# The place weights of a deformable convolution, kept place first and token second in SBUF

## What was changed

`lane` held token first and x second, as the matmuls leave it in PSUM, so the lookup's moving operand took every 32nd element, 128 bytes apart. It now holds x first and 128 tokens second. The lookup reads 128 elements that lie side by side. The turn is made in the eviction, whose input pattern takes 32 times 15 elements 128 bytes apart in PSUM and whose output pattern writes runs of 15 elements, 512 bytes apart from run to run. The number of instructions and their order stay; the last chunk evicts 8 tokens and not 9, since only 128 are used.

```diff
-        lane = part(STEPS * SLOTS * W)
+        lane = part(W * P).rearrange("p (x q) -> p x q", x=W)
...
-        lane3 = lane.rearrange("p (q w) -> p q w", w=W)
...
                 if c == 0 and u > 0:
                     a.wait_ge(*lk_t.done("lk", u - 1))
-                n = SLOTS * W
-                a.activation(lane[:, t0 * n:t1 * n], S1[(u * len(CHUNKS) + c) % 3][:, 0:(t1 - t0) * n], ACT.Copy)\
+                q0, q1 = t0 * SLOTS, min(t1 * SLOTS, P)
+                a.activation(lane[:, :, q0:q1],
+                             S1[(u * len(CHUNKS) + c) % 3][:, 0:(q1 - q0) * W].rearrange("p (q x) -> p x q", x=W),
+                             ACT.Copy)\
                     .then_inc(*ev_s.step(f"c{c}"))
...
                 for x_ in range(W):
-                    ins = pe.matmul(LK[:, (u % 4) * P:(u % 4 + 1) * P], vblk[s][:, x_, :], lane3[:, 0:P, x_],
+                    ins = pe.matmul(LK[:, (u % 4) * P:(u % 4 + 1) * P], vblk[s][:, x_, :], lane[:, x_, :],
                                     start=(x_ == 0), stop=(x_ == W - 1))
```

## What the kernel has to compute

```python
v = (x @ v_w + v_b).reshape(b_, h_, w_, G, C)            # G, C, K = 8, 32, 9
deform = (deform + prior) * sigmoid(scale) * MAX_SCALE   # K places (px, py) for each token and group
samp = gather(y0, x0) * (wy0 * wx0)[..., None] + gather(y0, x0 + 1) * (wy0 * wx1)[..., None] \
     + gather(y0 + 1, x0) * (wy1 * wx0)[..., None] + gather(y0 + 1, x0 + 1) * (wy1 * wx1)[..., None]
out = einsum('bhwgkc,bhwgk->bhwgc', samp, weights)       # then out @ out_w + out_b
```

## Baseline

| what | value |
|---|---|
| time, median of 3 runs | 2471.07 us (2468.38 to 2472.14) |
| the profiled execution | 2471.13 us, span 2469.3 us |
| busy share of PE, PEld, DVE, ACT | 88%, 82%, 44%, 48% |
| chain that ended last, by engine | PE 66%, ACT 21%, DVE 4%, issue 4% |
| chain that ended last, by line | L1228 37%, L1216 11%, L997 7%, L986 5%, L978 3% |
| window 1013.90 to 1028.00 us, a lookup | PE busy 14.10 us, ACT 0.00, DVE 3.29; granted clock 0.88 |
| window 1000.00 to 1013.80 us, before it | PE busy 10.63 us, ACT 12.80, DVE 9.69; granted clock 1.00 |
| L1143, a PSUM eviction in the attention stage, writes in runs of 16 | 575 ns mean for 128x512 |

### Profiler output for the unedited kernel

The page is one execution under the profiler, slowest core; times in us unless marked ns, Lnnn a source line. Parts: engine busy times, 40 slices in busy tenths (PEclk is TensorE's granted clock), DMA queues, the critical chain, the costliest instruction groups (busy, mean ns, idle before and its releaser), DMA issues.

```text
span 2469.3 us, 34337 instructions
## 1 busy us (share of the span) xinstructions
PE 2171.3 (88%) x13728; PEld 2026.3 (82%) x13728; DVE 1095.2 (44%) x1791; ACT 1173.2 (48%) x2430; POOL 152.2 (6%) x150
## 2 busy tenths in 40 slices
PE   4999999998999999899999989999967788778666
PEld 2999999988899998889999888999846677677555
DVE  5453343554344355433444533343125555546235
ACT  2554544544455455444545544454333566556232
POOL 1000000000010000001000000100010400101124
PEclk7899999998999999899999989999979799889678
DMA  5700000000000000000000000000041211212130
GB/s 104 214 7 5 12 1 1 1 16 5 5 20 1 1 1 16 5 5 19 1 1 9 1 1 1 7 1 1 10 123 41 72 42 52 60 39 74 41 107 28
DMA packets 129762, 70.98 MB, mean 29 GB/s; under 512 B 53682, under 2 KB 121849, under 8 KB 129604
## 3 DMA queue, kind: packets, MB, share of 16 engines
q1 hardware_dynamic: 124740, 58.86, 9.0%
q0 software_dynamic: 4864, 9.93, 1.2%
HBM read 40.76 MB, written 29.21 MB: 28 GB/s over the span
## 4 chain that ended last, share of the span: by engine, by line
PE 66%; ACT 21%; DVE 4%; issue 4%; POOL 1%; DMA 1%; POOLq 0%; ACTq 0%; DVEq 0%
PE LK L1228 37%; PE S L1216 11%; ACT arena L997 7%; ACT arena L986 5%; ACT arena L978 3%; PE S L1321 3%; PE RT L1405 2%; ACT arena L982 2%; PE S L1378 2%; PE PX L1334 1%; PE S L1397 1%; PE LK L1397 1%; ACT arena L1136 1%; PE OF L1334 1%; PE VX L1366 1%
## 5 line engine op out<-in xcount | busy, mean ns | idle before, releaser
L1228 PE MATMUL LK<-arena 128*128 128x128 f32 x4096 | 916.5, 398 | 26.5 <-ACT arena L997 25.2
L1228 PEld LDWEIGHTS LK<-arena 128*128 128x128 f32 x4096 | 844.0, 217 | 84.2 <-ACT arena L997 36.1
L654 DVE TENSOR_TENSOR arena<-arena 108x2560 f32<-108x2560 f32 (+1 forms) x128 | 386.9, 3023 | 880.6 <-PE S L1216 880.2
L1216 PEld LDWEIGHTS S<-arena 108*128 108x128 f32 x5504 | 639.5, 194 | 14.1 <-DMA b<-in_L_ffn_b 10.2
L1216 PE MATMUL S<-arena 108*128 108x96 f32 x5504 | 640.1, 277 | 11.8 <-DMA b<-in_L_ffn_b 10.0
L1008 ACT ACTIVATE arena<-LK 128x128 f32<-128x128 f32 x64 | 17.8, 278 | 797.2 <-PE LK L1228 797.2
L997 ACT ACTIVATE arena<-S 128x480 f32<-128x480 f32 (+1 forms) x576 | 323.3, 563 | 73.1 <-PE S L1216 73.0
L986 ACT ACTIVATE arena<-arena,small 108x640 f32<-108x640 f32 (+1 forms) x384 | 324.8, 893 | 0.0
L638 DVE TENSOR_TENSOR arena<-small,PX 108x1280 f32<-108x1280 f32 (+1 forms) x128 | 197.0, 1580 | 0.0
L528 POOL DMA_INDIRECT xbuf<-pay,slots x64 | 63.0, 984 | 2059.9 <-DVE pay L738 1716.4
L978 ACT ACTIVATE arena<-arena 108x1280 f32<-108x1280 f32 (+1 forms) x128 | 172.8, 1350 | 11.9 <-DVE arena L638 11.9
(11 more groups left out here) (204 smaller groups left out, 1947.7 us busy)
## 6 DMA issues: line engine op xcount, KB each, us to landing
arena<-vpad SPq DMA_DIRECT2D x320, 40.0 KB
xbuf<-first_row SPq DMA_DIRECT2D x1, 5330.0 KB, 29.8
arena<-xbuf SPq DMA_DIRECT2D x8, 650.0 KB, 8.8
vdr<-arena SPq DMA_DIRECT2D x32, 128.0 KB, 1.7
arena<-vdr SPq DMA_DIRECT2D x32, 128.0 KB, 3.0
xbuf<-first_row SPq DMA_DIRECT2D x1, 2706.0 KB, 25.6
arena<-xbuf SPq DMA_DIRECT2D x8, 330.0 KB, 6.0
ybuf<-arena SPq DMA_DIRECT2D x8, 320.0 KB, 2.5
```

Source lines behind the costliest of these rows:

```text
L654: v.tensor_tensor(left[h][0:ROWS, 0:b - a, :, :], apart[h][0:ROWS, 1, 0:b - a, :].unsqueeze(2).to_broadcast([ROWS, b - a, GS, H]), wm[0:RO ...
L1216: ins = pe.matmul(S1[k % 3][:, (t - t0) * n:(t - t0 + 1) * n], left[h][0:ROWS, t - a, :, :].rearrange("p g y -> p (g y)"), right[h][0:ROWS ...
L1228: ins = pe.matmul(LK[:, (u % 4) * P:(u % 4 + 1) * P], vblk[s][:, x_, :], lane3[:, 0:P, x_], start=(x_ == 0), stop=(x_ == W - 1))
```

## On the chip

Run time went down by 16.7%.

The kernel takes 2057.56 us (median of 4 runs, 2056.78 to 2059.45) where it took 2470.03 us (4 runs, 2468.38 to 2472.14). The ratio is 0.8331, with a 95% interval of 0.8316 to 0.8345: 412.5 us less. The profiled execution took 2057.52 us.

What follows compares the result with a forecast made beforehand. The prediction took TensorE's lookups and ScalarE's evictions, in turns, to bound the kernel. Saving 397 us on lookups, nearly all reaching the end, gave 2074 us, with at most 32 us lost on evictions; forecast 2075 us, range 2035 to 2180 us.

Steps and rivals of the forecast that it cites:

- The lookup is on the path that sets the end: Deformable stage: the 32 lookup matmuls and ScalarE's evictions both lie on the path, so nearly all the saving reaches the end.
- The period: Deformable stage: about 30 us (1013.88 to 1044.01), repeated 64 times, with TensorE and ScalarE taking turns.
- The pitch of a contiguous matmul record: Lookup: 125 ns a record when contiguous against 221 strided; 64 records take 8.0 us, saving 6.2 us each.
- its other case: Lookup: 2045 us if its pitch comes down to the first matmuls' 116 ns a record.
- 397 us: Lookup: total saving forecast from contiguous reads, 6.2 us for each of 64 lookups.
- The turned eviction: ScalarE's eviction, 563 ns, nine times a unit: writes in runs of 15 free, PSUM reads at most a tenth, 32 us.
- The way to slower: Eviction: scattered PSUM reads make each 2.5 times as long, 1.4 us, adding 485 us, giving 2559 us; slower had chance 0.05.

## Afterwards

### Why the prediction was right

The forecast was 2075 us in a range of 2035 to 2180 us; 2057.56 us was measured. The main cause is the one it named: the lookup's moving operand was read 128 bytes apart, which made its matmuls take twice their time. A lookup of 32 matmuls went from 14.32 to 7.41 us where the clock was full, 64 of them lost 416.8 us of TensorE's busy time, and the span lost 413.6 us. With the contiguous lookup and the old eviction the kernel took 2052.5 us; with the turned eviction and the old lookup 2472.03 us. Nothing else in the change carries any gain.

- **The lookup is on the path that sets the end.** Right. A plain unit, one that routes no tokens, shrank by 6.9 us, just what its lookup lost. The period was misread, though: 30 us, with TensorE and ScalarE in turns, is what the 12 units take that also route tokens. In the other 52, mostly 26.0 us long, TensorE alone was the limit, busy for 25.95 of 26.05 us in the one shown.
- **The pitch of a contiguous matmul record.** It was put at 125 ns, from 16 records in another stage, and 8.0 us a lookup. It is 7410 / 64 = 116 ns at the full clock, a size that the forecast gave only as its other case (2045 us; by its own terms the sum comes to 2041). The old lookup was put at 14.16 us, from a unit that routes, and takes 14.32 in the others. With 6.9 us for each of 64 lookups, 442 us, the time would have been 2029 us, just under the range.
- **The clock.** The forecast did not price it. The strided lookup took 14.2 to 14.3 us whatever clock was granted; the contiguous one takes 7.41 us at the full clock and 8.6 to 10.1 us in the 12 units that route tokens, where TensorE idles over 3 us first and the clock granted during the lookup is 0.71 to 0.85. That gave back 499.7 - 64 x 7.41 = 25 us. It made up for more than half of what the sum had too little, so that 397 us came out near the 412.5 measured. That the two misses had opposite signs was luck.
- **The turned eviction.** At most a tenth, 32 us, was expected; 12 ns on 563 were measured, and 5 us of the time. With the first matmul making the turn the eviction reads PSUM in order and still takes 574 ns, so the reads 128 bytes apart cost nothing here.
- **The way to slower.** It asked for evictions of 1.4 us from scattered reads of PSUM. No run has them. The cost exists on the other side: with each element written 512 bytes behind the last, an eviction takes 971 ns and the kernel 2272.03 us, 214 us more than the changed one for 222 us of added eviction time. In size the forecast was right that eviction time is paid nearly in full. Of how it is paid it had one part: TensorE waited 70 us more in front of the lookups, and the lookups themselves took 60 us more, 49 of 64 above 8.0 us, at a lower granted clock (0.81 in most).

What then sets the time? In plain units it is TensorE, busy for 18.54 of 19.15 us. With four of ScalarE's activations moved into the lookup these units stayed at 19.15 us. In units that also route tokens it is ScalarE's queue: with its copies for the routing moved ahead of three activations for the next unit, TensorE waited 17.5 us for the copies instead of 46.3, and the kernel took 2010.58 us.

### What to carry to other kernels

Compare the pitch of a long run of matmuls with that of others of the same type and width; where it is about double at full clock, look at how far apart the moving operand's elements lie. Let another engine make the turn, and choose the side: here the evictions took PSUM reads 128 bytes apart and writes in runs of 15 for 12 ns, and single scattered writes cost 408 ns. Here the matmuls that were held up by their reads took no longer at a lowered clock, and the mended ones do. So once such matmuls are mended, the idle stretches in front of them can cost twice, and the order of work on the engine that it waits for is worth a look.

### What the runs showed of the hardware

- f32 matmuls of 128 columns nearly kept their pitch with the elements of the moving operand 8 bytes apart (7.52 us for 64 records, against 7.41 at 4 bytes) and took double at 16, 32, 124 and 128 bytes (14.32 to 15.18 us).
- The strided lookup hardly cares for TensorE's clock: 14.32 us where 1.00 was granted and 14.15 to 14.24 us in the units that route tokens, where 0.79 to 0.91 was granted during it. At the lower clock (0.53 granted over the stretch) a contiguous matmul of this width costs 3.67 us for 16 records, 229 ns, as much as the strided one at 14.32 / 64 = 224 ns. Reading 128 bytes apart costs about what half the clock (1.2 for 2.4 GHz) does, and the two do not add.
- An f32 matmul of 96 columns that writes PSUM 60 bytes apart is not slower (639.3 us for 5504 records in both patterns).
- ScalarE's copies of 480 f32 elements from PSUM to SBUF took 578 ns with both sides in order, 594 ns with reads 128 bytes apart and writes in runs of 15, and 1011 ns with reads in order and every write 512 bytes behind the last.
- Where the granted clock fell in a lookup, TensorE had in most cases just idled in front of it. With that wait shortened by the order of ScalarE's queue, one of the units that route tokens had a clock of 1.00 and took 20.30 us where its like took 24.42. With slower evictions, which make TensorE idle 2 to 3 us in units that route nothing, 49 of the 64 lookups took 8.0 us or more, against 14. So the clock falls with the idling and not only in units that route tokens. But 2.05 us of idling was followed by a lookup of 7.41 us in one unit and of 9.04 us in another, and what decides between them the runs do not show.
